# A graph layer's aggregation kernel: where TensorE's visit stands in the middle groups

**Trace summary.** One profiled execution on the slowest core, in us unless ns is written; L12 is line 12 of the kernel. 1 busy time (PEld: TensorE's weight loads), 2 busy tenths in 40 slices (PEclk: granted clock), 3 DMA queues, 4 the chain that ended last, 5 costly groups with the idle time before them and its releaser, 6 DMA issues.

```text
span 3417.7 us, 40429 instructions
## 1 busy us (share of the span) xinstructions
PE 1737.9 (51%) x6722; PEld 1257.9 (37%) x6723; DVE 992.2 (29%) x4164; ACT 406.7 (12%) x1209; POOL 1567.2 (46%) x1637
## 2 busy tenths in 40 slices
PE   0157545454446555434655544545655445553557
PEld 0035334343334343323443433333443334332445
DVE  3834222222223232212322222222232222222325
ACT  2811000001001011000110101010110010100012
POOL 6454534444454454435444444445545345444540
PEclk9978767777777677777777767777777677776778
DMA  6843433333333333323333333333333333333331
GB/s 243 261 126 101 114 84 99 100 101 93 93 98 101 90 107 103 88 77 98 104 101 102 105 88 98 93 97 100 109 103 100 80 94 110 104 99 87 107 95 51
DMA packets 372309, 359.31 MB, mean 105 GB/s; under 512 B 258336, under 2 KB 315744, under 8 KB 371968
## 3 DMA queue, kind: packets, MB, share of 16 engines
q0 software_dynamic: 78192, 213.62, 21.4%
q1 hardware_dynamic: 237184, 90.49, 10.5%
q10 hardware_dynamic: 56592, 51.54, 4.8%
HBM read 328.99 MB, written 26.48 MB: 104 GB/s over the span
## 4 chain that ended last, share of the span: by engine, by line
SPq 54%; issue 35%; another core or an unknown queue 3%; PE 3%; DVE 2%; ACT 2%; DMA 0%; DVEq 0%; ACTq 0%
SPq L430 43%; SPq L426 6%; SPq L364 3%; PE acc_banks L702 1%; ACT ring L847 1%; DVE x_stats L1138 1%; SPq L363 1%; PE agg_bank L553 0%; ACT xs L847 0%; PE z_bank L541 0%; SPq L415 0%; PE agg_bank L558 0%; PE y_bank L541 0%; DVE x_mv L1121 0%
## 5 line engine op out<-in xcount | busy, mean ns | idle before, releaser
L478 POOL DMA_INDIRECT ring<-h_table,src_all x1541 | 1479.7, 960 | 1676.4 <-PE acc_banks L702 1201.6
L702 PE MATMUL acc_banks<-ring,onehot 128*128 128x320 f32 x3274 | 1017.2, 471 | 377.0 <-DMA ring<-h_table 334.2
L702 PEld LDWEIGHTS acc_banks<-ring,onehot 128*128 128x128 f32 x3274 | 679.8, 211 | 689.3 <-issue 474.9
L1270 DVE TENSOR_SCALAR onehot<-iota,dst_rel 128x128 f32<-128x128 f32 x1664 | 374.1, 297 | 860.7 <-PE acc_banks L702 601.9
L541 PE MATMUL z_bank<-uT,wl 128*128 128x128 f32 x784 | 166.6, 380 | 596.1 <-ACT uT L764 594.7
L920 DVE TENSOR_TENSOR visit_rows<-agg_bank,visit_rows 128x256 f32<-128x256 f32 x98 | 41.6, 425 | 1368.4 <-remote 805.6
L764 ACT ACTIVATE uT<-z_bank,fp 128x128 f32<-128x128 f32 x196 | 78.9, 453 | 2494.9 <-remote 1375.2
L541 PEld LDWEIGHTS z_bank<-uT,wl 128*128 128x128 f32 x784 | 147.7, 281 | 615.9 <-ACT uT L764 614.3
L547 PE MATMUL z_bank<-ident,z 128*128 128x128 f32 x196 | 42.6, 303 | 490.9 <-DMA ring<-h_table 485.7
L547 PEld LDWEIGHTS z_bank<-ident,z 128*128 128x128 f32 x196 | 27.6, 152 | 516.3 <-issue 494.2
L553 PE MATMUL agg_bank<-wm,ST 128*128 128x256 f32 (+1 forms) x582 | 186.5, 442 | 27.6 <-issue 27.5
(11 more groups left out here) (176 smaller groups left out, 1177.4 us busy)
## 6 DMA issues: line engine op xcount, KB each, us to landing
ring<-h_table SPq DMA_DIRECT2D x4096, 1.0 KB
ring<-edges SPq DMA_DIRECT2D x205, 256.0 KB
ring<-h_table,src_all POOLq DMA_INDIRECT x1541
h_in<-h_table ACTq DMA_DIRECT2D x98, 128.0 KB
visit_rows<-h_table ACTq DMA_DIRECT2D x98, 128.0 KB
visit_rows<-x ACTq DMA_DIRECT2D x98, 128.0 KB
out<-o ACTq DMA_DIRECT2D x93, 128.0 KB
xs<-x SPq DMA_DIRECT2D x10, 896.0 KB
```

Of the source, the lines that this page charges most:

```text
L478: nc.gpsimd.indirect_dma_start(out=ring[:, k * G + j, 0:D], out_offset=None, in_=rows, in_offset=bass.IndirectOffsetOnAxis(ap=src_all[:, g ...
L702: return nc.tensor.matmul(acc_of(at), onehot[:, hot + j, :], rhs[:, slot * G + j, :], start=False, stop=True, skip_group_check=True)
L1270: op = nc.vector.tensor_scalar(onehot[:, ((k + AHEAD) % OG) * G + j, :], iota[:, :], dst_rel[:, bass.ds((g + AHEAD) * G + j, 1)], None, AL ...
```

**Timings so far.**

| what | value |
|---|---|
| runs | 3418.26 us median of 3 (3401.79 to 3425.15) |
| profiled execution | 3419.03 us, span 3417.7 us |
| busy: PE, PE weight loads | 1737.9 us (51%), 1257.9 us (37%) |
| busy: VectorE, ScalarE, GpSimd | 992.2 us (29%), 406.7 us (12%), 1567.2 us (46%) |
| mean granted TensorE clock | 0.754 of full speed |
| DMA | 359.31 MB, mean 105 GB/s |
| indirect gathers (GpSimd, ring<-h_table) | 1541, 960 ns each |
| single-row loads (SyncE, ring<-h_table) | 4096, 1.0 KB each |

**Reference program.**

```python
h = jnp.maximum(_layernorm(x, axis=-1), 0.0)          # x: 12500 x 256
msg_in = jnp.concatenate([h[src], edge_attr_64], axis=-1)      # 212500 x 320
agg = jax.ops.segment_sum(msg_in @ W_message, dst, num_segments=12500)
t = layer_norm(relu(agg) + h, ln_aggr_scale, ln_aggr_bias)
for i, (W, b) in enumerate(zip(Ws, bs)):               # three 256 x 256 layers
    y = t @ W + b
    t = t + (relu(y) if i < 2 else y)
out = x + layer_norm(h + t, ln_out_scale, ln_out_bias)
```

**Patch.** The branch that was taken for the end's groups alone is taken for the middle groups too. The split visit does the same matmuls as the other one; the tiles from the fourth to the seventh and then the closing matmul stand behind its layer matmuls, ahead of the wait for ScalarE's copy of the sums.

```diff
@@ -716,7 +716,7 @@
                         tile(j)
                     rows_of(tiles - 1)
 
-                if fetched == "tail":
+                if fetched in ("middle", "tail"):
                     for j in range(SPLIT):
                         rows_of(j)
                         tile(j)
```

**After the run.** Slower: a run takes 1.8% more time than it did.

The changed kernel took 3485.71 us (median of 10 runs, 3470.81 to 3505.07), the kernel before 3423.44 us beside it (10 runs, 3401.79 to 3437.27): ratio 1.018, interval 1.015 to 1.0216. The forecast was 3409 us. The profiled execution took 3497.59 us, its span is 3496.3 us: 78.6 us more than the span of before (the medians lie 62 us apart).

What follows compares the result with a forecast made beforehand. The prediction took SyncE's one-row loads, slowed by GpSimd's gathers, to bound the kernel, with nothing gained or lost in the loop. Only the end was to save time: 3418 less 9 is 3409 us, between 3378 and 3438.

Steps and rivals of the forecast that it cites:

- GpSimd gathers just as long in all, so SyncE is slowed just as long: In the loop: no row, gather or matmul is removed, so the gathers' slowing of SyncE's row loads stays the same.
- shortens nothing: At a group's slow tile: the visit is over when the rows land, but SyncE has gone on; no loop gain.
- way to a slower kernel: Later slot freeing not taken up in 18 us waits, or SyncE's rows meeting more gathering: 1.5 us for 32 rounds, 3457 us.
- way to a faster kernel: Gathers restarted 8 us earlier at a slow tile leave SyncE longer free stretches: 2 us a round, 3345 us.
- The end: After the last slow tile: the 9.7 us visit can be done in the 18 us of waiting, saving 9 us.
- The cost of the later slots: In groups without the slow tile: slots free 4 us later a visit, near 12 us per six groups, absorbed by row waits.

**Why the prediction was wrong.**

In what follows a slow tile is one that SyncE loads as 128 single rows, in every sixth middle group; a visit group is a group that ends a block and so holds a visit; a round runs from the last row of one slow tile to the last row of the next. SyncE works the rows in sets of 32 and pauses between the sets to issue an edge load and read the next 32 addresses; GpSimd's gathers come in bursts of about 20 us. A series is a set of kernels measured together.

What held: SyncE's row loads set the time of the loop; TensorE's waits for them take up the later freeing of slots. With the visit split only in the middle groups without a slow tile, the kernel was 1.2% faster than the kernel before beside it, where it was feared that this part would cost.

The main cause of the loss: at a slow tile in a visit group, TensorE now frees slots and GpSimd starts gathering 6.0 us after the last row instead of 11.2 us. That shifts the gathers against SyncE's own sequence of row sets, so that the pauses in which SyncE reads addresses fall between the gather bursts, where 32 rows would have taken 10.24 us, and no longer inside them, where 32 rows take up to 27 us. The 15 rounds that begin with such a tile went from 97.5 to 101.7 us in the first pair of traces, 63 us in all. Shown by moving that start alone: 6.3 us of filler on GpSimd (instructions whose result nothing uses) in the changed kernel in each of these rounds put the start back to 12.4 us and brought them to 95.8 us, the other rounds stayed as they were, and the kernel took 3429 us, 2% below the kernel before in the same series. With the visit split only in the slow groups the kernel took 3503 us, with it split only in the others 3456 us, beside the same 3492 us of the kernel before.

The step that failed is "GpSimd gathers just as long in all, so SyncE is slowed just as long". The first half is right (1479.7 us of gathers before, 1472.2 us after). The second takes SyncE as working without a break. It pauses for some 3 us or more after every 32 rows, 19 us a round, and how much of that is hidden by gathers depends on where the bursts stand: 9.4 us a round before, 1.2 us after, in the 15 rounds. The bursts let through 49 rows of 128 either way, and the pauses outside them grew from 9.8 to 13.7 us. The sentence that in the loop the early visit "shortens nothing" was right and missed that it can lengthen: an engine off the critical path, when freed sooner, disturbed the one on it. The prediction's way to a slower kernel named "SyncE's rows meet more gathering" at 1.5 us a round; it was 2.8 us (86 us over 31 rounds), with no more gathering but other places for the pauses, and slower by over 1% got a chance of 0.10. Its way to a faster kernel had the event right, gathers restarted sooner at a slow tile (8 us foreseen, 5.2 us measured), and the sign wrong.

The end: the prediction had the visit behind the last slow tile, 9.7 us, done in the wait ahead of it, and so 9 us saved; measured were 4.0 us (from the last row to the end, 74.3 to 70.3 us). The part of the visit behind the last rows shrank from 9.7 to 3.0 us, but the 24 matmuls behind it took 9.27 instead of 6.62 us. The time at the lower clock behind the long wait had been spent in the visit (granted clock 0.56, then 1.00 in those matmuls) and now reached into the matmuls (0.74): 6.7 - 2.65 = 4.0 us.

The cost of the later slots: the prediction had each slot of a visit group freed 4 us later, wholly taken up by TensorE's waits. The gaps between bursts in the 15 rounds grew by 2.4 and 3.4 us. They are taken up as waiting, but they too move the bursts; how much of the rounds' length is theirs and how much the early start's is not told apart in the changed kernel.

What stays open: the size of the loss is that of one series. Beside the kernel before at 3423, 3511 and 3479 us, the ratio was 1.018, 1.000 and 1.005. The changed kernel hardly moves (3486 to 3508 us); the kernel before does. In its two traces, 70 us apart, the 15 rounds took 97.5 and 100.4 us, which is 44 of the 70 us. Within a trace, the granted clock of its visit decides a part of this: where it was 0.53 to 0.59, the first burst came 11.9 to 12.7 us after the last row and the rounds were 3 to 4 us shorter than where it was 0.78 to 0.85 and the burst came after 9.5 to 10.1 us. But both traces hold about as many rounds of the one sort as of the other, so that does not explain the step between series. What does, and why its other rounds differ by 1.5 us too, no run shows. A shorter filler of 3 us in the kernel before, which put most starts at 15 us, made it 1.1% slower. So the start has a window and not a threshold, and its edges are known only from the starts that occurred.

**What to carry to other kernels.**

When two engines' transfers slow each other, total busy time is not enough: lay the bursts of one over the pauses of the other for one round before costing a change that lets either start sooner. Freeing a buffer earlier can cost time if the engine that was waiting for it disturbs the one that sets the pace, and a cheap test is to hold that engine back by a few microseconds of filler. The unchanged kernel's own median moved by 3% between series here, more than the change cost, so compare within a series, more than once.

**What the runs showed of the hardware.**

- A one-row load of 1 KB leaves SyncE's queue every 0.32 us with no gather at work, and mostly at 0.73, 1.4 or 2.1 us in a burst of gathers, the larger steps later in the burst; the 16 DMA engines were busy for only 0.35 of the loop meanwhile. The Trainium skill, DMA: Bandwidth & Descriptors, section "Issuing engines are not separate DMA queues", says that transfers started by different engines run on the same 16 DMA engines and interleave. That GpSimd's gathers slow SyncE's rows in this trace fits it; where on the way the rows are held up, no run shows. The amount is the measurement's: 49 rows in 59 us of gathers, or 1.2 us a row.
- Reading 32 registers from an on-chip table takes SyncE 2.03 us (median of 128), and with the edge load a pause between sets is about 3 us with no gather at work (median 2.9 us), and 4.3 us in a burst.
- Where TensorE's visit ran slower, the round was shorter: in the kernel before, a granted clock of 0.53 to 0.59 in the visit's first 10 us went with a first burst 11.9 to 12.7 us after the last row and, in most such rounds, 4 us or more of SyncE's pauses inside the gathers (13 of 15 rounds); at 0.78 to 0.85 the burst came 9.5 to 10.1 us after it, and that held in 3 of 15.
